# Graph network kernel: destination sums on TensorE in the last part, stores of scanned sums per half, one semaphore clear per part

**Profile.** The page is one execution under the profiler, slowest core; times in us unless marked ns, Lnnn a source line. Parts: engine busy times, 40 slices in busy tenths (PEclk is TensorE's granted clock), DMA queues, the critical chain, the costliest instruction groups (busy, mean ns, idle before and its releaser), DMA issues. The chain is left out here.

```text
span 3704.9 us, 40353 instructions
## 1 busy us (share of the span) xinstructions
PE 1344.4 (36%) x4314; PEld 798.9 (22%) x4314; DVE 2839.6 (77%) x13000; ACT 1808.6 (49%) x7178; POOL 2344.5 (63%) x2412
## 2 busy tenths in 40 slices
PE   0011220002553545555510354677772441222221
PEld 0000000001223532222200122455551110222220
DVE  7875673735996977999969798587884888777775
ACT  0001222302882226888850487488884882355553
POOL 7765763766775527777740577377775771477776
PEclk9997555556777877777755677788885555555555
DMA  2213331024544633444411444344442441333331
GB/s 59 64 49 95 128 121 27 1 75 140 157 142 139 194 117 113 130 131 130 131 38 82 160 155 133 107 147 146 146 131 91 156 156 36 58 77 73 73 73 47
DMA packets 210231, 391.48 MB, mean 106 GB/s; under 512 B 52155, under 2 KB 133233, under 8 KB 208318
## 3 DMA queue, kind: packets, MB, share of 16 engines
q1 hardware_dynamic: 130270, 241.94, 18.8%
q0 software_dynamic: 77952, 140.46, 16.4%
q10 hardware_dynamic: 1888, 7.89, 0.6%
HBM read 216.57 MB, written 176.55 MB: 106 GB/s over the span
## 5 line engine op out<-in xcount | busy, mean ns | idle before, releaser
L1383 POOL DMA_INDIRECT big<-sums,s_dstart_i x392 | 374.9, 956 | 267.6 <-issue 135.9
L2519 POOL DMA_INDIRECT v_y<-mixed,dst_start_i x196 | 188.2, 960 | 156.7 <-POOLq L970 91.4
L2212 POOL DMA_INDIRECT out_rows<-g_result,s_scatter x196 | 206.9, 1056 | 91.7 <-issue 56.5
L906 POOL DMA_INDIRECT gd_ring<-in_x,dst_gather x196 | 185.7, 948 | 99.1 <-issue 55.2
L2212 POOL DMA_INDIRECT out_rows<-v_result,d_scatter x196 | 196.2, 1001 | 77.0 <-issue 57.3
L1318 POOL DMA_INDIRECT back<-record,edge_of x196 | 190.1, 970 | 84.7 <-issue 55.2
L2254 POOL DMA_INDIRECT big<-mixed_m,src_start_i x196 | 187.2, 955 | 74.4 <-issue 59.4
L612 POOL DMA_INDIRECT big<-in_x,src_gather x196 | 190.8, 973 | 67.5 <-issue 61.2
L1072 POOL DMA_INDIRECT big<-hidden,src_start_i x196 | 187.7, 958 | 66.9 <-issue 58.5
L1075 POOL DMA_INDIRECT aj<-hidden_aj,dst_start_i x196 | 188.1, 960 | 59.7 <-issue 59.1
L1841 ACT ACTIVATE zn_below<-psum 125x512 f32<-125x512 f32 (+1 forms) x108 | 49.0, 526 | 348.1 <-PE psum L1894 343.8
(11 more groups left out here) (601 smaller groups left out, 6776.0 us busy)
## 6 DMA issues: line engine op xcount, KB each, us to landing
sums<-big SPq DMA_DIRECT2D x14, 1848.0 KB, 5.9
zc_x<-in_x SPq DMA_DIRECT2D x38, 625.0 KB
out_rows<-zc_result SPq DMA_DIRECT2D x38, 625.0 KB
zn_x<-in_x SPq DMA_DIRECT2D x36, 625.0 KB
out_rows<-zn_result SPq DMA_DIRECT2D x36, 625.0 KB
hidden<-h_hid SPq DMA_DIRECT2D x28, 462.0 KB
x_dst<-gd_ring SPq DMA_DIRECT2D x28, 448.0 KB, 2.5
hr_keys<-sorted_keys SPq DMA_DIRECT2D x28, 448.0 KB
```

The source lines that it names most:

```text
L906: gp.indirect_dma_start(out=ring[:, t % RING, :], out_offset=None, in_=B["x"], in_offset=bass.IndirectOffsetOnAxis(ap=B["dst_gather"][:, t ...
L1383: gp.indirect_dma_start(out=big[:, t, :], out_offset=None, in_=B["sums"][layer], in_offset=bass.IndirectOffsetOnAxis(ap=B["s_dstart_i"][:, ...
L2212: gp.indirect_dma_start(out=B["out"], out_offset=bass.IndirectOffsetOnAxis(ap=B[name][:, t:t + 1], axis=0), in_=result[c % 2][:, g, :], in ...
L2519: gp.indirect_dma_start(out=ys[c % 2][:, g, :], out_offset=None, in_=B["mixed"], in_offset=bass.IndirectOffsetOnAxis(ap=B["dst_start_i"][: ...
```

**Timings so far.**

- median of 3 runs: 3712.22 us (3710.36 to 3714.82)
- profiled execution, its own time: 3706.64 us
- its span: 3704.9 us
- busy, share of the span: VectorE 77%, GpSimd 63%, ScalarE 49%, TensorE 36%
- VectorE scans of `running_sums`: 780 instructions, 198.9 us
- VectorE adding of the carried row in the convolutions: 392 instructions, 106.5 us
- GpSimd gathers of the last part: 196, 960 ns each
- GpSimd scatters of the last part: 196, 1001 ns each
- TensorE's granted clock: half of full speed in many stretches

**Computes.**

```python
# layer 0, hconv, run twice (row = src, col = dst)
xw = x @ W
logits = leaky_relu((xw @ a_i)[row] + (xw @ a_j)[col], 0.2)
alpha = segment_softmax(logits, col, N)
edge_feat = B_inv[:, None] * segment_sum(alpha[:, None] * xw[row], col, N)   # sums by destination
out = D_inv[:, None] * segment_sum(alpha[:, None] * edge_feat[col], row, N) + b   # sums by source
# layer 1
h = gelu(concat([H[src], edge_attr]) @ W1 + b1, approximate=False)
agg = segment_sum(h @ W2 + b2, dst, N)                                       # sums by destination
y = layernorm(H + agg) * gamma + beta
# around each layer: x = layernorm(x + layer(x))
```

**Patch.**

- The third `running_sums` (edge network) is gone. The last part makes these sums with `RunSums` on TensorE from keys in destination order, in tiles of 128 consecutive edges, with a short extra chunk for runs that cross tiles. What it needs (keys, starts, counts, scatter indices by tile) is prepared by a new class `Targets` in the first convolution's first part.
- In the convolutions the scanned sums are stored while and after the scans, in eight pieces, four for each half; the row that is carried into a partition is then added to one stored row for each partition, by one indirect gather, one addition and one indirect scatter. The part that added it to all rows is gone.
- The record gathers are split 48 and 148 over two parts instead of 24, 126 and 46 over three.
- The semaphores of a part are cleared by one call with their list.
- The edge network's first gather waits for nothing; the edge attributes are transposed there on TensorE.

```diff
-SHARES = (24, 126, 46)
+SHARES = (48, 148)
 def semaphore(nc, ctx, name):
     handle = nc.alloc_semaphore(name)
-    ctx.callback(nc.clear_and_free_semaphores, [handle])
+    ctx.taken.append(handle)
     return handle
 def phase(nc):
     ctx = ExitStack()
+    ctx.taken = []
     ctx.callback(nc.all_engine_barrier, sem_only=True)
+    ctx.callback(nc.clear_and_free_semaphores, ctx.taken)
     return ctx
...
-def running_sums(nc, B, o, scale, name, more=None):
+def running_sums(nc, B, layer, scale):
...
+        pieces = ((1, 168, 196), (1, 140, 168), (1, 112, 140), (1, 99, 112), (2, 71, 99), (2, 43, 71), (2, 15, 43), (2, 0, 15))
...
+        @block.sync
+        def _(sp):
+            table = B["sums"][layer].rearrange("(p t) d -> p t d", t=T)
+            for done, first, last in pieces:
+                sp.wait_ge(summed, 130 * done)
+                sp.dma_start(table[:, first:last, :], big[:, first:last, :]).then_inc(stored, 16)
+            sp.wait_ge(stored, 16 * len(pieces))
+        @block.gpsimd
+        def _(gp):
+            if layer == 0:
+                records.gather(gp, 0, records.n - 30)
+            else:
                 for part in reversed(range(PARTS)):
+                    scale_rows(nc.gpsimd, part, DVE_END, POOL_END).then_inc(pool_scaled, 1)
+            gp.wait_ge(stored, 16 * len(pieces))
+            gp.wait_ge(cleared, 1)
+            index = bass.IndirectOffsetOnAxis(ap=B["joined_at"][:, 0:1], axis=0)
+            gp.indirect_dma_start(out=joining[:, :], out_offset=None, in_=B["sums"][layer], in_offset=index,
+                                  bounds_check=EP - 1, oob_is_err=False).then_inc(joining_in, 16)
+            if layer == 0:
+                records.gather(gp, records.n - 30, records.n)
+            gp.wait_ge(joining_up, 1)
+            gp.indirect_dma_start(out=B["sums"][layer], out_offset=index, in_=joining[:, :], in_offset=None,
+                                  bounds_check=EP - 1, oob_is_err=False).then_inc(joined_out, 16)
+            if layer == 0:
+                records.arrived(gp)
+            gp.wait_ge(joined_out, 16)
...
             dve.wait_ge(extra_up, 1)
-            nc.vector.tensor_copy(q["extra"][:, :], B["ps"][0][:, 0:W])
+            dve.wait_ge(joining_in, 16)
+            nc.vector.tensor_tensor(joining[:, 0:130], joining[:, 0:130], B["ps"][0][:, 0:130], ALU.add).then_inc(joining_up, 1)
...
-    running_sums(nc, B, "d", ex, f"se{layer}_", (lambda inner: Records(nc, inner, B, 1)) if layer == 0 else None)
-    with phase(nc) as ctx:
...
-            with dve.Fori(0, T // 14, 1) as i:
-                for j in range(14):
-                    t = i * 14 + j
-                    nc.vector.scalar_tensor_tensor(
-                        out=row(big[:, bass.ds(t, 1), 0:130]), in0=ps[0][:, 0:130], scalar=q["fix"][:, bass.ds(t, 1)],
-                        in1=row(big[:, bass.ds(t, 1), 0:130]), op0=ALU.mult, op1=ALU.add).then_inc(fixed, 1)
...
-            store_sums(sp, B, layer, stored, fixed)
-            sp.wait_ge(stored, 16 * 7)
+    running_sums(nc, B, layer, ex)
...
+class Targets:
+    def send_keys(self, act):
+        B, keys = self.B, self.B["d_keys"]
+        act.dma_start(keys[1:EP + 1].rearrange("(p t) -> p t", t=T), B["dst_key"][:, :]).then_inc(self.keys_kept, 16)
...
+        act.wait_ge(self.keys_kept, 32)
+        act.dma_start(self.last[:, :], self.by_tiles(keys[1:EP + 1])[:, :, P - 1], allow_slow_non_contiguous=True)\
+           .then_inc(self.last_up, 16)
...
+        act.wait_ge(self.spread, 1)
+        act.dma_start(B["d_counts"].rearrange("(p t) -> p t", t=T), self.count[:, :]).then_inc(self.counts_kept, 16)
...
+    def crossed(self, dve):
...
+        dve.wait_ge(self.turned, 1)
+        v.tensor_copy(B["src_start_t"][:, :], ps[5][:, 0:T])
+        v.tensor_copy(B["dst_start_t"][:, :], ps[5][:, T:2 * T])
+        v.tensor_copy(B["d_count"][:, 0:T], ps[7][:, 0:T])
...
 # the edge network, first part
-            nc.vector.memset(big[:, 0:T, 129], 1.0).then_inc(cleared, 1)
-            gp.wait_ge(cleared, 1)
-                                      in_offset=bass.IndirectOffsetOnAxis(ap=B["src_start_i"][:, t:t + 1], axis=0))\
+                                      in_offset=bass.IndirectOffsetOnAxis(ap=B["src_start_t"][:, t:t + 1], axis=0))\
...
-    running_sums(nc, B, "d", None, "su_")
 # the last part: VectorE
-                    for g in range(G):
-                        ins = fix_step(nc, B, "d", full[slot][:, g, :], c * G + g, extra)
-                    ins.then_inc(fixed, 1)
+                if newest and tiles(c) == G:
+                    runs.picks(dve, c, pair, slot)
...
+                if newest and tiles(c) != G:
+                    dve.wait_ge(product, c)
+                    runs.cross(dve, ps[1], flipped)
-            turns(dve, C, 3, body, [(fin, 5)])
+            turns(dve, C + 1, 3, body, [(fin, 5)])
 # TensorE
-                for g, o in enumerate(bank_rows(ps, 0)):
-                    ins = nc.tensor.transpose(o, full[slot][:, g, 0:D], B["ident"][:, :])
-                ins.then_inc(turned, 1)
+                if tiles(c) == G:
+                    runs.sums(pe, c, slot, bank_rows(ps, 0))
+                    pe.wait_ge(copied, c + 1)
+                else:
+                    runs.carry(pe, ps[0], ps[1])
+                    pe.wait_ge(runs.crossed, 1)
 # ScalarE
+                    act.wait_ge(copied, c + 1)
+                    runs.ends(act, c, flipped[:, :])
 # SyncE
-            table = B["x_dst"].rearrange("(p t) d -> p t d", t=T)
+            table = B["x_dst"].rearrange("(t p) d -> p t d", p=P)
...
+                    runs.load_keys(sp, c + 2)
 # GpSimd
-            for c in range(C + 3):
+            for c in range(C + 4):
...
+                elif c == C:
+                    gather_fixed()
...
+            gp.wait_ge(done, C + 1)
+            scatter_fixed(gp, B["out"], B["d_fix_out"], lambda a: result[0][0:TH, a, :], fixed)
+            gp.wait_ge(fixed, 16 * FIXED)
```

More of the change, by code:

```diff
@@ L197, in program @@
         s_key_t, share = sb("s_key_t", [P, T]), sb("share", [P, T])
+        src_start_t, dst_start_t = src_gather, dst_gather
+        d_key_t, d_fix_count = place, sb("d_fix_count", [P, FIXED])
+        d_fix_start, d_fix_out = (sb(n, [P, FIXED], I32) for n in ("d_fix_start", "d_fix_out"))
         fix_at, fix_out, fix_x = (sb(n, [P, FIXED], I32) for n in ("fix_at", "fix_out", "fix_x"))
@@ L396, in vector @@
         propagate(dve, nc, B, o, fin, B["place"][:, :], q["start"], self.spare, self.sent, self.came, 1)
[L398 to L401, removed]
     def tensor(self, pe):
@@ L944, in propagate, with propagate_pe @@
     dve.wait_ge(came, turn)
-    fin.after(nc.vector.scalar_tensor_tensor(out=out[:, :], in0=q["runs"][:, :], scalar=B["ps"][turn][:, 0:1],
+    fin.after(nc.vector.scalar_tensor_tensor(out=out[:, :], in0=q["runs"][:, :], scalar=B["ps"][turn if bank is None else bank][:, 0:1],
                                              in1=out[:, :], op0=ALU.mult, op1=ALU.add))
-def propagate_pe(pe, nc, B, o, spare, sent, came, turn):
+def propagate_pe(pe, nc, B, o, spare, sent, came, turn, bank=None):
     pe.wait_ge(sent, turn)
-    nc.tensor.matmul(B["ps"][turn][:, 0:1], B["orders"][o]["from_before"][:, :], spare[:, 0:1],
+    nc.tensor.matmul(B["ps"][turn if bank is None else bank][:, 0:1], B["orders"][o]["from_before"][:, :], spare[:, 0:1],
                      start=True, stop=True).then_inc(came, 1)
@@ L959, in edge_logits @@
     fin.after(nc.vector.scalar_tensor_tensor(out=out, in0=spare, scalar=0.2, in1=spare, op0=ALU.mult, op1=ALU.max))
-def running_sums(nc, B, o, scale, name, more=None):
-    q, big = B["orders"][o], B["big"]
-    dve_end, pool_end = (DVE_END, POOL_END) if more is None else (22, 22)
+def running_sums(nc, B, layer, scale):
+    q, big, name = B["orders"]["d"], B["big"], f"se{layer}_"
+    dve_end, pool_end = (22, 22) if layer == 0 else (DVE_END, POOL_END)
     with phase(nc) as ctx:
@@ L972, in sem @@
             return semaphore(nc, ctx, name + n)
-        own, act_scaled, pool_scaled, summed, extra_up = (
-            sem(n) for n in ("own", "act_scaled", "pool_scaled", "summed", "extra"))
-        extra = more(ctx) if more is not None else None
+        own, act_scaled, pool_scaled, summed, extra_up, stored, joining_in, joining_up, joined_out = (
+            sem(n) for n in ("own", "act_scaled", "pool_scaled", "summed", "extra", "stored", "joining_in", "joining_up",
+                             "joined_out"))
+        joining = ctx.enter_context(nc.sbuf_tensor(name + "joining", [P, W], F32))
+        cleared = sem("cleared")
+        records = Records(nc, ctx, B, 1) if layer == 0 else None
         mask = B["ps"][1][:, 0:PARTS * (PT + 1)].rearrange("p (k t) -> p k t", k=PARTS)
+        pieces = ((1, 168, 196), (1, 140, 168), (1, 112, 140), (1, 99, 112), (2, 71, 99), (2, 43, 71), (2, 15, 43), (2, 0, 15))
         block = ctx.enter_context(nc.Block())
@@ L983, in scale_rows @@
```

(144 more changed lines are left out.)

183 lines of the change are left out of this document (149 added, 34 removed).

**Forecast.** Each barrier-closed part counts at its longest chain: VectorE in the sums by destination, GpSimd's indirect transfers elsewhere. 69 + 30 + 12 + 70 - 10 = 171 us off 3712 gives 3541 us, range 3495 to 3590.

**Outcome.** New time over old: 0.9619, so faster.

The kernel after the change took 3571.41 us (median of 3 runs, 3568.7 to 3573.05) against 3712.22 us: ratio 0.9619, 95% interval 0.9597 to 0.9641, or 141 us less. The span of the profiled execution fell from 3704.9 to 3567.0 us, by 137.9.

What follows compares the result with a forecast made beforehand.

Steps and rivals of the forecast that it cites:

- one clear for each part: Gaps between parts, about 100 us in all: one semaphore clear for each part should give back about 70 us.
- the second convolution's pass: Second layer's sums: only the lower half's stores (about 22 us) and one gather, add, scatter (8) follow the scans; minus 30.
- the third scan: Edge network: the scan stretch removed whole, 69 us off; the last part's TensorE replacement brings no gain.
- the longer last part: Last part: short extra chunk with four more indirect transfers, longer drain, and loads in 512-byte rows; plus 10 us.
- the first convolution's pass: First layer's sums: 196 record gathers stay on GpSimd, about 250 of 282 us, moved but not fewer; minus 12 us.
- The feared case: Last part: 28 chunks stretched from about 18 to 25 us each, kernel about 3740 us; chance of slower 0.03.

**Why the forecast held, and which of its terms were wrong.**

The forecast was 3541 us with a range of 3495 to 3590; the kernel took 3571. The gain came from three places: one clear for each part (49 us), the second convolution's pass (37.5) and the third scan less the longer last part (57). The direction and most mechanisms held, but the gain was 141 us and not 171: two of five terms, the clears (70 forecast, 49 measured) and the first convolution's pass (12 forecast, nothing measured), are off by more than the rest together. The errors of the others are small or of the other sign, which kept the sum inside the range.

**The third scan is gone: right.** The forecast was 69 us and a replacement that costs nothing. The stretch of 69.1 us is gone. The sums now come from 196 multiplications on TensorE in the last part, and that part's chunks keep their 18.0 us, because they are set by GpSimd's 14 indirect transfers: at 0.96 to 1.00 us each and 0.3 us between them they make 18 us. With every picking instruction of the last part made twice, 39 us more of VectorE's busy time, the kernel took 3578.5 us, 7 us more than without. So work that stood alone in a part of its own moved below an engine that was the limit anyway.

**The second convolution's pass: right, and a little small.** The forecast was 30 us; with the clears given already, the change of the two passes took 37.5 us from it (156.3 to 118.8 us). Before, adding the carried row to all 196 columns took 53 us on VectorE, with the stores behind it; now 18 us of stores remain behind the last scan (forecast 22) and about 8 for one gather, one addition, one scatter and the change of parts. The forecast also counted from the start of the adding, at 2001.0 us; the scans had ended at 1997.7, and the 3.4 us between them, a change of parts, went as well.

**The first convolution's pass: wrong.** The forecast was 12 us less there besides the clears; measured was 1.4 us more (277.1 to 278.5) when the pass was changed on top of the clears, and 281.2 in the full change. The forecast had the right bound, 196 record gathers at 1.25 us (0.97 and 0.3 between), 245 us of the 282. Its error was to take 12 of the other us as removable, without saying which. They were not. With the clears alone the gathers waited for earlier ones to land for 2.9 us in the first part and, while the sums were stored, seven times for 1.6 to 1.8 us, 15.0 us in all; with the pass changed too they wait 3.4 us once and seven times for 0.8 to 2.4 us, 14.5 in all. One change of parts fell away, for which the gathers had stopped for 4.3 us. Against it stand the gather and scatter of the joined row, which take 2.7 us of GpSimd, and a stop of 7.1 instead of 5.0 us at the change of parts that is left. From the timelines, with the clears alone and then with the pass changed too:

```profile
616.12 3.73 POOL L1320 DMA_INDIRECT back<-record,edge_of  x1 [5.02 <-SPq L972]
781.96 0.94 POOL L1320 DMA_INDIRECT back<-record,edge_of  x1 [4.32 <-PEq L1171]
795.97 0.94 POOL L1320 DMA_INDIRECT back<-record,edge_of  x1 [1.84 <-DMA back<-record,edge_of]
```

```profile
649.34 3.85 POOL L1394 DMA_INDIRECT back<-record,edge_of  x1 [7.06 <-POOLq L1190]
714.62 0.94 POOL L1394 DMA_INDIRECT back<-record,edge_of  x1 [2.40 <-DMA back<-record,edge_of]
811.32 1.03 POOL L1086 DMA_INDIRECT se_joining<-sums,joined_at  x1 [0.30 <-issue]
850.13 1.03 POOL L1091 DMA_INDIRECT sums<-se_joining,joined_at  x1 [0.30 <-issue]
```

In the full change the waits grow to some 19 us, with two of 3.6 and 4.0 us in the part where `Targets` loads its keys. (Without `Targets` the first part's gathers ended 64 us after its start, with `Targets` 68.) With nearly all record gathers left out the old three parts took 180.0 us and the new two 145.4: there the change gives 35 us, 5 of which the clears gave in the full kernel. About 30 us are thus hidden behind GpSimd, and its gathers are why this pass gained nothing. The Trainium skill, page "GPSIMD Engine Reference", section "Key points", says that GpSimd is the only engine for indirect and gather DMAs; by that rule these gathers can't be handed to an idle queue, and here they all indeed stand on GpSimd.

**One clear for each part: the right mechanism, too large.** The forecast was 70 us; alone it gave 49. The forecast put the gaps between the parts at about 100 us and took 70 of them for removable. Measured from the end of the last instruction or issue of a part to the first of the next, they were 123 us in all, and with one clear they still add up to some 75. In the one ahead of the edge network, where the forecast took the 12 us after the landing for clearing, 6.9 of 13.8 us stay. Part of what stays is the landing of the transfers: in the last part a scatter's instruction ends at 3552.23 and what waits for it starts at 3554.50. The Trainium skill, page "Perfetto Trace Analysis", section "DMA Instruction — SWDGE (GPSIMD)", says that such an instruction's end is the end of descriptor generation and not of the movement; the trace agrees, with those 2.3 us:

```profile
3551.25 0.98 POOL L2350 DMA_INDIRECT out_rows<-v_result,d_scatter  x1 [0.31 <-DMA out_rows<-v_result,d_scatter]
3554.50 0.99 POOL L1685 DMA_INDIRECT out_rows<-v_result,d_fix_out  x1 [2.26 <-issue]
```

After the final scatter 9.8 to 10.2 us of span remain even so. The last part of the kernel before clears 32 semaphores, and the one clear took 4.0 us off its tail (13.8 to 9.8), 0.13 us for each. Two other gaps agree: the part ahead of the edge network clears 51 and its gap lost 6.9 us, 0.14 for each; the edge network's first part clears 25 and its gap lost 3.1 us (6.3 to 3.2), 0.13 for each. So the saving follows the number of semaphores, which stands in the source, and not the length of the gap.

**The longer last part: right.** The forecast was 10 us; with the clears and passes equal it grew by 11.5 us (536.2 to 547.7). Some 6 us of it lie between the 28th chunk's first gather and the end (60.6 to 66.4), where the extra chunk adds four indirect transfers and one more step to the drain. Nearly 5 lie at the start, up to the fifth chunk's first gather (62.0 to 66.8), which the forecast didn't name; what causes them was not tested. The feared case, chunks of 25 us, didn't come about, although the number of DMA packets in the steady 410 us rose from 13545 to 34333 and the DMA engines' share from 0.35 to 0.54.

**The sum.** 49 for the clears, 38 for the two passes together (37.5 in the second convolution), 57 for the third scan less the longer last part, less 2.6 in small differences: 141 us. Built up piece by piece, the times are 3710.4, 3661.6 with the clears, 3623.5 with the passes too and 3571.4 us with all the rest, where the third scan goes. (They add up to 139 us, since the kernel before took 3710.4 us beside these and 3712.2 beside the change.) The main causes of the outcome are thus the clears, the second convolution's pass and the third scan that is gone.

**What to carry to other kernels.**

Before pricing a change, ask of each part which engine's instructions fill it, and count them: 53 us of VectorE work taken out of parts that 196 indirect transfers filled gave nothing, the same work taken out of a part that VectorE ended gave 37 us. Work moved from a part of its own into one that another engine bounds is nearly free in the steady stretch, even if it adds instructions and traffic; here filling and draining cost 11.5 us of the 68.6. A gap between two parts holds the landing of the last transfer and more as well as the clean-up (75 of 123 us stayed); price the clean-up by what it does, here 0.13 to 0.14 us for each semaphore, and not by the whole gap.

**What the hardware showed beyond expectation.**

The last part loads one chunk's own rows with one transfer; these went from 128 pieces of 3.5 KB to 896 rows of 512 bytes, and key loads of the same size came in. Taken together, the hardware queue cost the DMA engines hardly more for a megabyte. Hardware and software queues of the two steady stretches, before and then after (packets, MB, share of 16 engines):

```profile
q0 software_dynamic: 10227, 19.69, 26.9%
q1 hardware_dynamic: 3312, 10.55, 8.2%
```

```profile
q0 software_dynamic: 10176, 19.65, 37.1%
q1 hardware_dynamic: 24144, 20.65, 16.7%
```

The hardware queue moved 10.55 MB for 8.2% and then 20.65 MB for 16.7%, 0.78 and 0.81% for a megabyte; how the second splits between short rows and key loads is not shown. It was the indirect transfers, whose number and bytes stayed, that held the engines longer, 37.1% instead of 26.9%. (In the kernel with the clears and passes alone it was 26.7%, in the one with the picks made twice 34.4%.) Either the company of many short packets or the new order of rows could be the reason; no run separates the two, and the time didn't suffer, since GpSimd's issuing was the limit.
